# Third group of modulation columns: one-column matmuls on TensorE in place of VectorE's sums

## The chip, the cores and the metric

One Trainium2 chip, all 8 cores. Each core works on its own share of the problem and talks to no other. The metric is the device time of the slowest core in microseconds (us).

## The reference, cut to what matters

A transformer block with adaptive layer norm. x is (4, 1024, 1024), c is (4, 1024), wmod is (1024, 6144).

```python
mod = (silu(c) @ wmod).reshape(4, 6, 1, 1024)
sa, ca, ga, sb, cb, gb = (mod[:, i] for i in range(6))
ga = sign(ga) * maximum(abs(ga), 0.25)          # gb the same
h = layernorm(x) * (1 + ca) + sa                # ca: scale, sa: shift
x = x + ga * attention(h, Wq, Wk, Wv, Wo, bo)   # 16 heads, causal
h = layernorm(x) * (1 + cb) + sb
x = x + gb * ffn(h)                             # linear layer + top-2 LoRA
```

The change concerns the two vectors sa and ca, for the last 256 of their 1024 features.

## The kernel before, in words

Two cores share a batch element; each takes 4 of its 8 query tiles ("own") and needs all 8 tiles for keys and values ("other" are the remaining 4). Activations are kept with features on the partitions, 8 feature tiles k of 128. Products are taken from fp32 values split in a high and a low part (hi x hi, hi x lo, lo x hi), so hT, W and others exist as `_hi` and `_lo`.

The program has a normalisation and first projections, then 8 pairs of heads (attention, with the projections of later pairs between), then the output projection and the feed-forward part. The change lies in the first of these. Its stages:

- x tiles are loaded, their statistics taken on VectorE, and normalised rows xn made (L986, L788). TensorE transposes them (L578).
- The shift and scale columns: silu(c) lies as c_silu[:, k], one column for each of 8 blocks of 128 rows of wmod. wmod's part for sa and ca comes in 16 pieces of 128x1024 (early_w, a ring of 8 buffers), ordered in three groups of feature tiles, MOD_GROUPS: tiles 0 to 3 (pieces 0 to 7), tiles 4 and 5 (pieces 8 to 11), tiles 6 and 7 (pieces 12 to 15). VectorE multiplies each block by c_silu[:, k] and adds it up (early_piece, L997 and L1000, into mod_acc or late_w). TensorE then adds over the partitions with one-column matmuls: weights are 128 columns of the sum, the moving operand is a column of ones, the output one column of psPV (early_columns, L569). ScalarE copies these into mod_cols (mod_columns, L795 and L796).
- 16 steps, FIRST_STEPS: steps 0 to 3 are own tiles 0 to 3, 4 to 7 other tiles 0 to 3, 8 and 9 own tiles 4 and 5, 10 and 11 other tiles 4 and 5, 12 and 13 own tiles 6 and 7, 14 and 15 other tiles 6 and 7. For each, ScalarE applies shift and scale (L825, into "affine", which shares the name Pb), rounds to the high part (L829), and GpSimd subtracts for the low part (L451). TensorE then multiplies (first_projection, L610): 9 matmuls in an own step, 3 in an other step. Steps 0, 8 and 12 are the first that need the columns of their group.

Every engine runs its instructions in the order in which they are written; semaphores alone join them. TensorE's order in this stage is given by the loop at L657: the high products of step i, the transposes in TRANSPOSES_BEHIND[i], the low product of step i, and then the columns of a group where COLUMNS_BEHIND names the step. So the second group's columns stand behind step 6, the third's behind step 10. After step 15 comes the projection of the first V unit (project, L545), and from there the attention.

VectorE, in its order, has the statistics of the other rows, then the sums of the second and third group, then the low part of step 15 (L1017), then the low parts of Q and K (L913, L916).

Of the kernel before, what the change touches and what calls it, by code (L numbers as in the profile page):

```python
# [25 lines left out]
P = 128  # L26
CORES = 8
B, S, E = 4, 1024, 1024
H = 16
D = E // H  # L30
KT = E // P
# [5 lines left out]
HALF = 512  # L37
# [67 lines left out]
EARLY_RING = 8  # L105
# [9 lines left out]
MOD_GROUPS = ((0, 1, 2, 3), (4, 5), (6, 7))  # L115
GROUP_PIECES = (range(0, 8), range(8, 12), range(12, 16))
FIRST_STEPS = tuple((half, k) for tiles in MOD_GROUPS for half in (OWN_HALF, OTHER_HALF) for k in tiles)
COLUMNS_BEHIND = {6: 1, 10: 2}
TRANSPOSES_BEHIND = {3: (0, 1), 4: (2,), 5: (3,), 6: (4,), 7: (5,), 10: (6,), 11: (7,)}
FIRST_Z = {unit: i + 1 for i, unit in enumerate((*HALF_UNITS[0], *HALF_UNITS[1], 4))}  # L120

# [67 lines left out]
def attention_phase(nc, x, c, wearly, wlate, wqkv, wo, w, lb, other_limit, mod_cols, identf, ones, ctxT, Wo, wo_at, ahead,  # L189
# [5 lines left out]
    with ExitStack() as ctx:  # L195
        def sb(name, shape, dt=F32):
            return ctx.enter_context(nc.sbuf_tensor(name, shape, dt))

        def sem(name):
            return ctx.enter_context(nc.semaphore(name))  # L200
# [31 lines left out]
        for g in range(2):  # L232
# [4 lines left out]
        early_w = [nc.alloc_sbuf_tensor_at(f"early_w{i}", [P, E], F32, offset=arena_at + 4 * TT * E + i * 4 * E)  # L237
                   for i in range(EARLY_RING)]
# [3 lines left out]
        ctx_lo = sb("ctx_lo", [D, 2 * P])  # L242
        late_w, acc = sb("late_w", [P, 2, E]), sb("mod_acc", [P, E])

        early_acc = (acc[:, :], late_w[:, 0, 0:HALF], late_w[:, 0, HALF:E])
        first_v_in = late_w[:, 1, :].rearrange("p (k q) -> p k q", q=P)
        affine = Pb.rearrange("p a (b q) -> p (a b) q", q=HALF)
        ident16, mask16 = sb("ident16", [P, P], BF16), sb("mask16", [P, 2 * P], BF16)
# [4 lines left out]
        c_in, c_exp, c_silu = sb("c_in", [P, KT]), sb("c_exp", [P, KT]), sb("c_silu", [P, KT])  # L253
# [4 lines left out]
        def psum(name, shape):  # L258
            return ctx.enter_context(nc.psum_tensor(name, shape, F32))
# [4 lines left out]
        psPV, psZ = psum("psPV", [P, HALF]), psX  # L264
# [8 lines left out]
        early_loaded = [sem(f"early_loaded{i}") for i in range(EARLY_RING)]  # L273
        c_exp_done, silu_chain, silu_ready = sem("c_exp_done"), sem("silu_chain"), sem("silu_ready")
# [3 lines left out]
        early_sum, early_cols, mod_ready, first_v_loaded = (  # L278
            sem("early_sum"), sem("early_cols"), sem("mod_ready"), sem("first_v_loaded"))
# [185 lines left out]
        def _(pe):  # L465
# [96 lines left out]
            def early_columns(group):  # L562

                pe.wait_ge(early_sum, KT * (group + 1))
                if group:

                    pe.wait_ge(mod_ready, 2 * group)
                for i in range(2 * len(MOD_GROUPS[group])):
                    last = pe.matmul(psPV[:, i:i + 1], early_acc[group][:, i * P:(i + 1) * P], ones[:, 0:1], start=True,  # L569
                                     stop=True)  # L570
                last.then_inc(early_cols, 1)

            def transpose_tile(half, k):
                if k == 0:
                    pe.wait_ge(xnorm_act, NORM_ACT * (half + 1))
                    pe.wait_ge(xnorm_dve, (OWN - NORM_ACT) * (half + 1))
                for t in range(OWN):
                    last = pe.transpose(psT[k % 2][:, t * P:(t + 1) * P], xn[:, half * OWN + t, k * P:(k + 1) * P],  # L578
                                        identf[:, :])
                last.then_inc(lnt_done, 1)  # L580

            def own_transposes(k):

                if k >= 2:
                    pe.wait_ge(raw_done, k - 1)
                transpose_tile(OWN_HALF, k)

            def other_transposes(k):

                if k < 2:  # L590
                    pe.wait_ge(raw_done, KT)
                else:
                    pe.wait_ge(lnaff_done, step_of(OTHER_HALF, k - 2) + 1)
                transpose_tile(OTHER_HALF, k)

            def first_projection(i, products):

                half, k = FIRST_STEPS[i]
                if 0 in products:
                    pe.wait_ge(lnhi_done, i + 1)  # L600
                elif i < len(FIRST_STEPS) - 1:
                    pe.wait_ge(lnlo_done, i + 1)
                else:
                    pe.wait_ge(lnlo_last, 1)
                for unit in HALF_UNITS[half]:
                    if i == 0 and 0 in products:
                        pe.wait_ge(w_ready, UNIT_OF[unit][0] + 1)
                    for product in products:
                        weight, moving = projection_operands(unit, k, product)
                        last = pe.matmul(first_bank[unit], weight, moving, start=k == 0 and product == 0,  # L610
                                         stop=k == KT - 1 and product == 1)
                    if k == KT - 1 and 1 in products:
                        last.then_inc(z_done, 1)
# [43 lines left out]
            for i in range(len(FIRST_STEPS)):  # L657
                first_projection(i, HIS_FIRST)
                for k in TRANSPOSES_BEHIND.get(i, ()):
                    other_transposes(k)  # L660
                first_projection(i, LO_SECOND)
                if i in COLUMNS_BEHIND:
                    early_columns(COLUMNS_BEHIND[i])

            for n in range(PAIRS):
                for j in range(SLOTS):
# [198 lines left out]
        def _(dve):  # L865
# [100 lines left out]
            def norm_rows(half):  # L966
                tiles = range(half * OWN, (half + 1) * OWN)
                for t in tiles:
                    dve.wait_ge(x_loaded[t], 16)
                    for part in range(2):  # L970
                        last = dve.bn_stats(st[:, t, 2 * part:2 * part + 2, :].rearrange("p a c -> p (a c)"),
                                            xn[:, t, part * HALF:(part + 1) * HALF])
                last.then_inc(bn_done, 1)
                dve.wait_ge(bn_done, half + 1)
                own = slice(half * OWN, (half + 1) * OWN)
                norm_statistics(dve, stat_step, OWN, st[:, own, :, :], dm[:, own, :], mean[:, own], rstd[:, own],
                                var[:, own], hvar[:, own], rtmp[:, own])
                dve.scalar_tensor_tensor(out=shift[:, own], in0=mean[:, own], scalar=-1.0, in1=rstd[:, own], op0=ALU.mult,
                                         op1=ALU.mult).then_inc(stats_ready, 1)

                dve.wait_ge(stats_ready, half + 1)
                for t in tiles[NORM_ACT:]:
                    dve.tensor_scalar(xn[:, t, :], xn[:, t, :], mean[:, t:t + 1], rstd[:, t:t + 1], ALU.subtract, ALU.mult
                                      ).then_inc(xnorm_dve, 1)

            def early_piece(i):  # L986

                group = 0 if i < 8 else 1 if i < 12 else 2
                columns = 2 * P * len(MOD_GROUPS[group])
                rows = E // columns  # L990
                first = (i - GROUP_PIECES[group][0]) * rows
                dve.wait_ge(early_loaded[i % EARLY_RING], 16 * (i // EARLY_RING + 1))
                for r in range(rows):
                    a, k = early_acc[group], first + r
                    w = early_w[i % EARLY_RING][:, r * columns:(r + 1) * columns]
                    if k == 0:
                        ins = dve.tensor_scalar(a, w, c_silu[:, k:k + 1], None, ALU.mult)  # L997
                    else:
                        dve.wait_ge(early_sum, KT * group + k)
                        ins = dve.scalar_tensor_tensor(out=a, in0=w, scalar=c_silu[:, k:k + 1], in1=a, op0=ALU.mult,  # L1000
                                                       op1=ALU.add)
                    ins.then_inc(early_sum, 1)
# [3 lines left out]
            for i in GROUP_PIECES[0]:  # L1006
                early_piece(i)
# [1 line left out]
            first_w_lo(1, W_in[:, 1, :, :])  # L1009
            first_w_lo(2, first_v_in)  # L1010
            norm_rows(OTHER_HALF)
            for group in (1, 2):
                for i in GROUP_PIECES[group]:
                    early_piece(i)

            dve.wait_ge(lnhi_done, len(FIRST_STEPS))
            dve.tensor_tensor(h_half(1, len(FIRST_STEPS) - 1), affine[:, (len(FIRST_STEPS) - 1) % 4, :],  # L1017
# [560 lines left out]
def program(nc, x, c, wearly, wlate, wqkv, wo, w, lb, bo, bw, gate_b, other_limit, out):  # L1578
    with ExitStack() as ctx:
# [17 lines left out]
        def view(name, shape, dt, offset):  # L1597
# [7 lines left out]
                   for t in range(1, OWN)]  # L1605
# [10 lines left out]

        banks = [ctx.enter_context(nc.psum_tensor(n, [P, f], F32)) for n, f in (("psA", E), ("psB", E), ("psX", HALF))]
        attention_phase(nc, x, c, wearly, wlate, wqkv, wo, w, lb, other_limit, mod_cols, identf, ones, ctxT, Wo, wo_at, ahead,
                        banks)
        feed_forward_phase(nc, x, mod_cols, identf, ones, ctxT, Wo, ahead, regions, banks, w, bo, bw, gate_b, out)  # L1620
# [57 lines left out]
```

## Time and profile before

| | us |
|---|---|
| median of 3 runs | 576.42 |
| lowest and highest | 574.94, 576.93 |
| the profiled execution | 575.23 |
| its span on the slowest core (core 7) | 573.4 |
| spans of all cores | 564.9 to 573.4 |

The time of an execution holds the span of the slowest core and 1.8 us around it. The profile shows core 7; times inside it count from the start of its span. TensorE (PE) is busy for 89% of the span, its weight loads (PEld, which lie beside its matmuls) for 74%, VectorE (DVE) 70%, ScalarE (ACT) 47%, GpSimd (POOL) 22%. Durations of matmuls in the profile include their run through the array, so neighbouring ones overlap: the distance from one start to the next is what one costs in a stream. One written fp32 matmul of one column is two instructions in the trace.

### The profile page before, as it was taken

How to read it: one execution, taken by the hardware profiler on the slowest of the kernel's cores; microseconds unless marked ns; L12 is line 12 of the kernel's file. 1: busy time of each engine (PE TensorE's matmuls, PEld its weight loads, DVE VectorE, ACT ScalarE, POOL GpSimd, SP SyncE). 2: the span in 40 equal slices, each digit the busy share in tenths (PEclk: the TensorE clock that was granted, in tenths of full speed). 3: DMA queues.
4: the chain of work that ended last, by engine and by line, in shares of the span. 5: the costliest groups of instructions: out<-in, count | busy, mean ns of one | idle time of the engine just before them, and what ended most of it. 6: DMA issues, size and time to landing. Idle time of an engine off the chain costs nothing. (4 is left out here: it accounts for less than half of the span.)

```text
span 573.4 us, 7443 instructions; the slowest of 8 cores (564.9 to 573.4 us)
## 1 busy us (share of the span) xinstructions
PE 510.0 (89%) x2712; PEld 427.1 (74%) x2712; DVE 402.0 (70%) x722; ACT 270.9 (47%) x503; POOL 125.0 (22%) x67
## 2 busy tenths in 40 slices
PE   0477789999999999999999999999887959699995
PEld 0365667878888888878888888888665837499995
DVE  3999557756855965974884784675486189878854
ACT  1556645645554654753664573545393144122320
POOL 1034631111110301201111111100079056100220
PEclk9979897999999999999999999999977988899999
DMA  7995043501512332242241150230297070110011
GB/s 210 336 347 170 1 143 123 171 13 66 170 52 73 116 107 73 88 133 75 75 147 63 53 179 1 75 109 2 77 290 276 1 239 1 38 38 1 38 39 71
DMA packets 16292, 61.34 MB, mean 107 GB/s; under 512 B 2304, under 2 KB 2688, under 8 KB 15232
## 3 DMA queue, kind: packets, MB, share of 16 engines
q1 hardware_dynamic: 16256, 60.87, 32.8%
q8 instruction: 22, 0.36, 0.3%
q14 instruction: 14, 0.11, 0.1%
HBM read 54.57 MB, written 2.10 MB: 99 GB/s over the span
## 5 line engine op out<-in xcount | busy, mean ns | idle before, releaser
L545 PE MATMUL psX<-hT_hi,W_hi 128*128 128x512 f32 x280 | 114.9, 410 | 0.7 <-ACT Zs L742 0.7
L545 PE MATMUL psX<-hT_lo,W_hi 128*128 128x512 f32 x280 | 110.6, 395 | 0.0
L545 PE MATMUL psX<-hT_hi,W_lo 128*128 128x512 f32 x280 | 110.3, 394 | 0.0
L445 POOL TENSOR_TENSOR W_lo<-W_in,W_hi 128x1024 fp32r<-128x1024 f32 x21 | 50.1, 2387 | 251.2 <-ACT W_hi L780 251.2
L719 ACT ACTIVATE PT_hi<-psT 128x512 fp32r<-128x512 f32 (+1 forms) x96 | 47.1, 526 | 52.3 <-PE psT L510 51.9
L895 DVE TENSOR_TENSOR PT_lo<-psT,PT_hi 128x512 fp32r<-128x512 f32 (+1 forms) x96 | 54.1, 590 | 12.0 <-ACT PT_hi L719 12.0
L545 PEld LDWEIGHTS psX<-hT_hi,W_lo 128*128 128x128 f32 x280 | 53.0, 189 | 11.2
L545 PEld LDWEIGHTS psX<-hT_hi,W_hi 128*128 128x128 f32 x280 | 53.2, 190 | 9.9 <-ACT Zs L742 1.1
L510 PE MATMUL psT<-identf,Pb 128*128 128x128 f32 x320 | 49.6, 285 | 12.3 <-DVE Pb L887 10.1
L887 DVE TENSOR_SCALAR Pb<-Pb,rinv 128x256 f32<-128x256 f32 (+1 forms) x64 | 59.8, 934 | 0.3
L545 PEld LDWEIGHTS psX<-hT_lo,W_hi 128*128 128x128 f32 x280 | 53.3, 190 | 8.9
L510 PEld LDWEIGHTS psT<-identf,Pb 128*128 128x128 f32 x320 | 37.4, 146 | 20.5 <-DVE Pb L887 13.6
L742 ACT ACTIVATE Zs<-psX 128x512 f32<-128x512 f32 x35 | 20.9, 598 | 63.6 <-PE psX L545 63.6
L529 PE MATMUL psPV<-PT_hi,Vs 128*128 128x256 f32 x192 | 48.2, 287 | 0.3 <-DVE Vs L922 0.3
L877 DVE TENSOR_REDUCE negmax<-psA 128x1 f32<-128x256 f32 (+1 forms) x32 | 22.0, 688 | 35.0 <-PE psA L495 34.5
L530 PE MATMUL psPV<-PT_lo,Vs 128*128 128x256 f32 x192 | 45.9, 285 | 0.0
L877 DVE TENSOR_REDUCE negmax<-psB 128x1 f32<-128x512 f32 (+1 forms) x32 | 30.4, 949 | 21.6 <-PE psB L495 21.5
L938 DVE SCALAR_TENSOR_TENSOR mod_acc<-late_w,c_silu,mod_acc 128x1024 f32<-128x1024 f32 x28 | 38.6, 1378 | 2.1 <-DMA late_w<-in_wlate 2.0
L529 PEld LDWEIGHTS psPV<-PT_hi,Vs 128*128 128x128 f32 x192 | 37.5, 195 | 1.9 <-DVE PT_lo L895 1.3
L530 PEld LDWEIGHTS psPV<-PT_lo,Vs 128*128 128x128 f32 x192 | 37.8, 197 | 0.0
L707 ACT ACTIVATE Pb<-psB,negmax 128x512 f32<-128x512 f32 (+1 forms) x32 | 28.9, 904 | 16.5 <-DVE negmax L877 16.5
L707 ACT ACTIVATE Pb<-psA,negmax 128x256 f32<-128x256 f32 (+1 forms) x32 | 22.1, 692 | 26.3 <-DVE negmax L877 26.3
(264 smaller groups left out, 1036.4 us busy)
## 6 DMA issues: line engine op xcount, KB each, us to landing
late_w<-in_wlate SPq DMA_DIRECT2D x32, 512.0 KB, 4.8
W_in<-in_wqkv SPq DMA_DIRECT2D x23, 512.0 KB, 4.4
early_w<-in_wearly SPq DMA_DIRECT2D x16, 512.0 KB, 17.7
Ww_in<-in_w SPq DMA_DIRECT2D x4, 1160.0 KB, 16.6
xn<-in_x SPq DMA_DIRECT2D x8, 512.0 KB, 14.8
Qx<-Qs SPq DMA_DIRECT2D x16, 256.0 KB, 3.5
Wo_in<-in_wo SPq DMA_DIRECT2D x4, 1024.0 KB, 12.3
xt<-in_x SPq DMA_DIRECT2D x4, 512.0 KB, 10.6
```

Of the source, the lines that this page charges most:

```text
L445: pool.tensor_tensor(out=W[1][:, part, :, :], in0=W_in[:, n % 2, :, :], in1=W[0][:, part, :, :].bitcast(F32), op=ALU.subtract).then_inc(w_ ...
L510: last = pe.transpose(psT[i % 2][:, t * P:(t + 1) * P], Pb[:, u % 2, (k0 + t) * P:(k0 + t + 1) * P], identf[:, :])
L529: pe.matmul(psPV[:, q], v, hi[:, k, q], start=k == 0, stop=False)
L530: last = pe.matmul(psPV[:, q], v, lo[:, k, q], start=False, stop=k == tiles - 1)
L545: last = pe.matmul(out, weight, moving, start=i == 0, stop=i == ZMM - 1)
L707: act.activation(Pb[:, u % 2, 0:width], psS[u % 2][:, 0:width], ACT.Exp, bias=negmax[:, u:u + 1], accum_out=rowsum[:, u:u + 1]).then_inc(e ...
L719: act.activation(hi[:, k0:k0 + nk, q:q + P], psT[i % 2][:, 0:nk * P].rearrange("p (k q) -> p k q", q=P), ACT.Copy).then_inc(pthi_done, 1)
L742: act.activation(Zs[:, :], psZ[:, :] if pair else first_bank[unit], ACT.Copy).then_inc(zs_done, 1)
L877: dve.tensor_reduce(negmax[:, u:u + 1], psS[u % 2][:, 0:key_tiles(u) * P], AX.X, ALU.max, negate=True).then_inc(max_done, 1)
L887: dve.tensor_scalar(Pb[:, u % 2, 0:width], Pb[:, u % 2, 0:width], rinv[:, u:u + 1], None, ALU.mult).then_inc(norm_done, 1)
L895: dve.tensor_tensor(lo[:, k0:k0 + nk, q:q + P], psT[i % 2][:, 0:nk * P].rearrange("p (k q) -> p k q", q=P), hi[:, k0:k0 + nk, q:q + P].bit ...
L938: ins = dve.scalar_tensor_tensor(out=acc[:, :], in0=late_w[:, i % 2, :], scalar=c_silu[:, k:k + 1], in1=acc[:, :], op0=ALU.mult, op1=ALU.add)
```

## The change

The third group's sums leave VectorE. In their place TensorE multiplies each piece directly: for each of the 4 pieces, 2 blocks k and 4 tiles of columns, a one-column fp32 matmul whose weights are the 128x128 block of wmod as it was loaded and whose moving operand is c_silu[:, k]; the 8 blocks are added up in psPV. That is 8 matmuls a piece, 32 in all, where 4 stood before. The pieces stand behind steps 8, 9, 10 and 11. The second group stays as it was.

```diff
--- before.py
+++ after.py
@@ -115,7 +115,8 @@
 MOD_GROUPS = ((0, 1, 2, 3), (4, 5), (6, 7))
 GROUP_PIECES = (range(0, 8), range(8, 12), range(12, 16))
 FIRST_STEPS = tuple((half, k) for tiles in MOD_GROUPS for half in (OWN_HALF, OTHER_HALF) for k in tiles)
-COLUMNS_BEHIND = {6: 1, 10: 2}
+COLUMNS_BEHIND = {6: 1}
+PIECE_BEHIND = {8: 12, 9: 13, 10: 14, 11: 15}
 TRANSPOSES_BEHIND = {3: (0, 1), 4: (2,), 5: (3,), 6: (4,), 7: (5,), 10: (6,), 11: (7,)}
 FIRST_Z = {unit: i + 1 for i, unit in enumerate((*HALF_UNITS[0], *HALF_UNITS[1], 4))}
 
@@ -242,7 +243,7 @@
         ctx_lo = sb("ctx_lo", [D, 2 * P])
         late_w, acc = sb("late_w", [P, 2, E]), sb("mod_acc", [P, E])
 
-        early_acc = (acc[:, :], late_w[:, 0, 0:HALF], late_w[:, 0, HALF:E])
+        early_acc = (acc[:, :], late_w[:, 0, 0:HALF])
         first_v_in = late_w[:, 1, :].rearrange("p (k q) -> p k q", q=P)
         affine = Pb.rearrange("p a (b q) -> p (a b) q", q=HALF)
         ident16, mask16 = sb("ident16", [P, P], BF16), sb("mask16", [P, 2 * P], BF16)
@@ -570,6 +571,25 @@
                                      stop=True)
                 last.then_inc(early_cols, 1)
 
+            def piece_columns(i):
+
+                tiles, first = MOD_GROUPS[2], GROUP_PIECES[2][0]
+                columns = 2 * P * len(tiles)
+                rows = E // columns
+                pe.wait_ge(early_loaded[i % EARLY_RING], 16 * (i // EARLY_RING + 1))
+                if i == first:
+                    pe.wait_ge(silu_ready, 1)
+
+                    pe.wait_ge(mod_ready, 4)
+                for r in range(rows):
+                    k = (i - first) * rows + r
+                    for a in range(2 * len(tiles)):
+                        w = early_w[i % EARLY_RING][:, r * columns + a * P:r * columns + (a + 1) * P]
+                        last = pe.matmul(psPV[:, a:a + 1], w, c_silu[:, k:k + 1], start=k == 0 and a == 0,
+                                         stop=k == KT - 1 and a == 2 * len(tiles) - 1)
+                if i == GROUP_PIECES[2][-1]:
+                    last.then_inc(early_cols, 1)
+
             def transpose_tile(half, k):
                 if k == 0:
                     pe.wait_ge(xnorm_act, NORM_ACT * (half + 1))
@@ -661,6 +681,8 @@
                 first_projection(i, LO_SECOND)
                 if i in COLUMNS_BEHIND:
                     early_columns(COLUMNS_BEHIND[i])
+                if i in PIECE_BEHIND:
+                    piece_columns(PIECE_BEHIND[i])
 
             for n in range(PAIRS):
                 for j in range(SLOTS):
@@ -985,7 +1007,7 @@
 
             def early_piece(i):
 
-                group = 0 if i < 8 else 1 if i < 12 else 2
+                group = 0 if i < 8 else 1
                 columns = 2 * P * len(MOD_GROUPS[group])
                 rows = E // columns
                 first = (i - GROUP_PIECES[group][0]) * rows
@@ -1009,9 +1031,8 @@
             first_w_lo(1, W_in[:, 1, :, :])
             first_w_lo(2, first_v_in)
             norm_rows(OTHER_HALF)
-            for group in (1, 2):
-                for i in GROUP_PIECES[group]:
-                    early_piece(i)
+            for i in GROUP_PIECES[1]:
+                early_piece(i)
 
             dve.wait_ge(lnhi_done, len(FIRST_STEPS))
             dve.tensor_tensor(h_half(1, len(FIRST_STEPS) - 1), affine[:, (len(FIRST_STEPS) - 1) % 4, :],
```

TensorE before, from the end of step 10 to the beginning of step 12 (psPV takes the columns, late_w holds the third group's sums, psT takes transposes, psX, psB and psA projections):

```order
L610 MATMUL psB<-hT_lo,W_hi 128x512 [waits lnlo_done]
L569 MATMUL psPV<-ones,late_w 128x1 [waits mod_ready,early_sum]
L569 MATMUL psPV<-ones,late_w 128x1 x3
L610 MATMUL psB<-hT_hi,W_hi 128x512 [waits lnhi_done]
L610 MATMUL psB<-hT_hi,W_lo 128x512
L578 MATMUL psT<-identf,xn 128x128 [waits lnaff_done]
L578 MATMUL psT<-identf,xn 128x128 x3
L610 MATMUL psB<-hT_lo,W_hi 128x512 [waits lnlo_done]
L610 MATMUL psX<-hT_hi,W_hi 128x512 [waits lnhi_done]
```

TensorE after, the same stretch:

```order
L630 MATMUL psB<-hT_lo,W_hi 128x512 [waits lnlo_done]
L588 MATMUL psPV<-c_silu,early_w_95 128x1 [waits early_loaded6]
L588 MATMUL psPV<-c_silu,early_w_95 128x1 x7
L630 MATMUL psB<-hT_hi,W_hi 128x512 [waits lnhi_done]
L630 MATMUL psB<-hT_hi,W_lo 128x512
L598 MATMUL psT<-identf,xn 128x128 [waits lnaff_done]
L598 MATMUL psT<-identf,xn 128x128 x3
L630 MATMUL psB<-hT_lo,W_hi 128x512 [waits lnlo_done]
L588 MATMUL psPV<-c_silu,early_w_96 128x1 [waits early_loaded7]
L588 MATMUL psPV<-c_silu,early_w_96 128x1 x7
L630 MATMUL psX<-hT_hi,W_hi 128x512 [waits lnhi_done]
```

The wait for VectorE's sum (early_sum) is gone, two groups of 8 columns stand in the place of one of 4, and the last of them stands directly ahead of step 12 with nothing between. Two more such groups stand behind steps 8 and 9.

VectorE before, from the last row of the second group's sums to the low part of step 15:

```order
L1000 SCALAR_TENSOR_TENSOR late_w<-early_w_92,c_silu,late_w 128x512 x2
L997 TENSOR_SCALAR late_w<-early_w_93,c_silu 128x512
L1000 SCALAR_TENSOR_TENSOR late_w<-early_w_93,c_silu,late_w 128x512
L1000 SCALAR_TENSOR_TENSOR late_w<-early_w_94,c_silu,late_w 128x512 x2
L1000 SCALAR_TENSOR_TENSOR late_w<-early_w_95,c_silu,late_w 128x512 x2
L1000 SCALAR_TENSOR_TENSOR late_w<-early_w_96,c_silu,late_w 128x512 x2
L1017 TENSOR_TENSOR hT_lo<-Pb,hT_hi 128x512
```

VectorE after, the same stretch and what follows:

```order
L1022 SCALAR_TENSOR_TENSOR late_w<-early_w_91,c_silu,late_w 128x512 x2
L1022 SCALAR_TENSOR_TENSOR late_w<-early_w_92,c_silu,late_w 128x512 x2
L1038 TENSOR_TENSOR hT_lo<-Pb,hT_hi 128x512
L935 SCALAR_TENSOR_TENSOR Qs_77<-psX,Qs_77 64x512 x2
L938 TENSOR_TENSOR Ks_79<-psB,Ks_79 64x4x128 x4
```

Eight operations are gone; step 15's low part follows the second group directly.

## Rows read from the trace of the kernel before

**Rows 1.** The page: busy time and share, and TensorE's clock in 40 slices

```profile
PE 510.0 (89%) x2712; PEld 427.1 (74%) x2712; DVE 402.0 (70%) x722; ACT 270.9 (47%) x503; POOL 125.0 (22%) x67
...
PEclk9979897999999999999999999999977988899999
```

**Rows 2.** TensorE's waits, 54 to 77: total us, times, longest us

```profile
PE psPV L569 <- DVE late_w L1000: 2.3, 1, 2.3
PE psX L610 <- ACT hT_hi L829: 1.3, 2, 0.7
PE psB L610 <- POOL hT_lo L451: 0.3, 1, 0.3
```

**Rows 3.** TensorE's timeline: start us, us, what, [idle before <- releaser]

```profile
57.43 0.50 PE L610 MATMUL psX<-hT_hi,W_hi 128*128 128x512 f32 x1 [0.69 <-ACT hT_hi L829]
...
61.66 0.39 PE L610 MATMUL psB<-hT_hi,W_hi 128*128 128x512 f32 x1
61.89 0.39 PE L610 MATMUL psB<-hT_hi,W_lo 128*128 128x512 f32 x1
...
62.47 0.47 PE L610 MATMUL psB<-hT_lo,W_hi 128*128 128x512 f32 x1
65.21 1.05 PE L569 MATMUL psPV<-ones,late_w 128*128 128x1 f32 x8 [2.27 <-DVE late_w L1000]
66.13 0.48 PE L610 MATMUL psB<-hT_hi,W_hi 128*128 128x512 f32 x1
...
67.03 0.58 PE L610 MATMUL psB<-hT_lo,W_hi 128*128 128x512 f32 x1
68.19 0.80 PE L610 MATMUL psX<-hT_hi,W_hi 128*128 128x512 f32 x1 [0.58 <-ACT hT_hi L829]
...
76.49 0.39 PE L545 MATMUL psT<-hT_hi,W_hi 128*128 128x512 f32 x1
```

**Rows 4.** VectorE's timeline, the third group's sums and what follows

```profile
54.32 1.48 DVE L997 TENSOR_SCALAR late_w<-early_w,c_silu 128x512 f32<-128x512 f32 x1
55.83 9.32 DVE L1000 SCALAR_TENSOR_TENSOR late_w<-early_w,c_silu,late_w 128x512 f32<-128x512 f32 x7
72.21 0.69 DVE L1017 TENSOR_TENSOR hT_lo<-Pb,hT_hi 128x512 fp32r<-128x512 f32 x1 [7.05 <-ACT hT_hi L829]
```

**Rows 5.** ScalarE's timeline, from the third group's columns to step 12's operand

```profile
66.30 0.17 ACT L795 ACTIVATE mod_cols<-psPV 128x2 f32<-128x2 f32 x1 [4.88 <-PE psPV L569]
...
67.51 0.63 ACT L829 ACTIVATE hT_hi<-Pb 128x512 fp32r<-128x512 f32 x1
```

**Rows 6.** Windows: length, busy us of each engine, clock, DMA share, GB/s

```profile
53.00:55.00 2.00, 1.66 (x11) 1.09 (x9) 2.00 (x2) 0.41 (x1) 2.00 (x2) 1.00 0.00 0
65.20:67.20 2.00, 1.99 (x15) 1.85 (x15) 0.00 (x0) 0.86 (x3) 0.00 (x0) 1.00 0.00 0
68.20:74.00 5.80, 5.80 (x14) 4.54 (x15) 0.69 (x1) 3.88 (x6) 3.86 (x3) 0.50 0.00 0
```

**Rows 7.** Windows around the first group's columns (16 instructions from 31.32 on)

```profile
31.30:33.10 1.80, 1.77 (x16) 1.78 (x16) 1.80 (x2) 1.06 (x1) 0.00 (x0) 1.00 0.98 385
33.20:35.20 2.00, 0.08 (x1) 0.00 (x0) 2.00 (x4) 1.76 (x5) 0.00 (x0) 0.50 0.98 293
```

**Rows 8.** Core 2: TensorE's timeline from the third group's columns to step 12

```profile
62.05 1.87 PE L569 MATMUL psPV<-ones,late_w 128*128 128x1 f32 x8 [2.29 <-DVE late_w L1000]
63.77 0.77 PE L610 MATMUL psB<-hT_hi,W_hi 128*128 128x512 f32 x1
...
66.05 0.63 PE L610 MATMUL psX<-hT_hi,W_hi 128*128 128x512 f32 x1
66.48 0.63 PE L610 MATMUL psX<-hT_hi,W_lo 128*128 128x512 f32 x1
```

**Rows 9.** GpSimd's timeline: the low parts of steps 8 to 11

```profile
57.45 6.37 POOL L451 TENSOR_TENSOR hT_lo<-Pb,hT_hi 128x512 fp32r<-128x512 f32 x4 [1.94 <-ACT hT_hi L829]
```

## The prediction, made before the changed kernel was run

> **What bounds the kernel now.** I read four views, in this order. The page first: TensorE is busy for 89% of the span, and its clock line is full but for a few slices [rows 1]. So a microsecond by which TensorE comes later in the opening stage is a microsecond of the end, unless something behind it has slack. Then the waits of TensorE in the stretch of the change: the longest is the 2.3 us for VectorE's last sum of the third group [rows 2]. Then the timelines. TensorE's says that step 10 begins at 61.66, its last matmul at 62.47, that the four column matmuls begin only at 65.21, and that step 12 begins at 68.19, after 0.58 us more of idling for ScalarE [rows 3]. VectorE's says why: the eight sums of the third group fill 54.32 to 65.15, and after them VectorE has nothing to do until 72.21 [rows 4]. Last the windows, for the clock: TensorE ran step 11 at a granted clock of 1.00 (2.4 GHz) and the steps behind it, from 68.2 to 74.0, at 0.50 (1.2 GHz) [rows 6]. The matmuls of 512 columns start 0.227 us apart at the full level (61.66 to 61.89 is one such distance) and 0.43 at the lower one (66.05 to 66.48 on core 2) [rows 3, 8].
>
> **The change, part by part.** All places are on core 7, the slowest; step 12 beginning at 68.19 and the first matmul of the next phase, at 76.49, are the marks.
>
> 1. Removed from VectorE: eight operations of 512 columns, 1.48 + 9.32 us [rows 4]. None of it was in the way of anything but the columns, since VectorE's next work waits for ScalarE [rows 4]. What goes from the path is the wait: 65.21 less the 62.70 at which step 10's last matmul lets go (62.47 + 0.23), 2.5 us.
>
> 2. Added to TensorE: 4 pieces x 2 k x 4 column tiles = 32 fp32 matmuls of one column, against 4 before. The 4 before are the same operation (128x128 weights, one moving column, two instructions each): they begin at 65.21 and the next matmul at 66.13, 0.92 us, 0.23 each [rows 3]. So 32 take 7.36 us at the full clock, 6.44 more than now. Nothing covers them, because they stand in TensorE's own order. They don't wait for data: DMA share is 0.00 at 53 to 55, so all pieces have landed before 57.43 [rows 6], and ScalarE copies the group-1 columns ahead of step 8's first operand, in its own order. Per instruction that is 0.115 us (8 in 0.92). The Trainium skill, "TensorE: Matmul & The Clock Gate", section "Back-to-back issue gap", states a floor of about 25 ns from one small matmul to the next; by it alone the 64 instructions would be an estimate of 1.6 us, and the whole change a gain, which is the rival of the hidden loads below. The trace does not agree for columns that each load 128x128 weights, and I take the row.
>
> 3. Moved: the third group's last column now stands behind step 11 instead of ahead of it. ScalarE's chain from the columns to step 12's first operand (two copies, affine, rounding) takes 66.13 to 68.19, 2.06 us, on the path [rows 3, 5]; of it 1.13 us was covered by step 11 (66.13 to 67.03 + 0.23). Now step 11 is spent first and TensorE stands still for all 2.06. POOL's low parts of steps 8 to 11 were done by 63.82 [rows 9] and stay ahead.
>
> Laid out from 57.43 at full clock: steps 8 and 9 take 4.23 (to 61.66), step 10 1.04 (to 62.70), step 11 1.13, the columns 7.36, the chain 2.06. Sum 15.82, so step 12 begins at **73.25** instead of 68.19: 5.06 us later. The removed 2.5 us of waiting and the now joined use of the four column matmuls are in this difference.
>
> 4. The clock. From step 12 to 76.49 stand 24 matmuls. At 0.227 they take 5.45; they took 8.30, so the lower level cost 2.85 us before. Does the change take that cost away? The reason for hoping is that the 2.5 us hole goes. The rows speak against it: one-column matmuls didn't hold the clock where the trace has them. At 31.3 to 33.1 TensorE is "busy" 1.77 of 1.80 us with 16 such instructions, and from 33.2 the clock is 0.50 [rows 7]; at 65.2 to 67.2 it is busy 1.99 of 2.00, eight of them such instructions, and the clock falls again [rows 6]. In the new order step 10 begins at 57.43 + 4.23 + 3.68 = 65.34 (two pieces come first), and then step 10, 8 columns, step 11, 8 columns and 2.06 us of standing still follow each other up to 73.25, the two steps being 2.2 of these 7.9 us. I expect the fall before step 12, somewhere in step 11; that place is my choice between the bounds below. On core 2, where the lower level already held there, the four columns took 62.05 to 63.77 (0.43 each) and step 11 63.77 to 66.05 (2.3, against 1.13) [rows 8]. So piece 15 costs 8 x 0.20 = 1.6 us more, half of step 11 0.5, and the steps behind lose about the 2.85 that they lose now. The last cancels against before.
>
> Sum: 5.06 + 1.6 + 0.5 = **+7.2 us**. On the profiled execution's 575.23 that is 582.4; the median of the runs shown is 1.2 above it, so 583.6. Nothing behind takes it back: the next phase, the exchange of Q and the late loads all start from these same projections.
>
> Bounds of the clock term. Below: it never falls from step 8 on; then 73.25 + 5.45 = 78.70 against 76.49, +2.2 us. Above: it falls as step 10 ends (16 columns x 0.20 = 3.2, step 11 1.1) and stays low through all 24 matmuls (4.8): 78.70 + 9.1 = 87.8, +11.3 us.
>
> **The rivals.**
>
> *The clock holds until step 12 or throughout.* For it: 18 dense matmuls of steps 8 and 9 lie close ahead, and the clock didn't fall around the group-1 columns (53 to 55 has 1.00) [rows 6]. Against it: [rows 7]. With the fall at step 12 as now it is +5.1 (581.5), without any +2.2 (578.6). The second has 0.10; the first belongs to the forecast's case.
>
> *A long fall*, +9 to +11.3, 585.4 to 587.7. For it: short dense stretches of 1.1 us at the lower level may not bring the clock back, and the pieces are twice as long there. Against it: two dense steps stand ahead of it. 0.20.
>
> *Faster than before: the loads hide.* In the dense steps a weight load lies beside the matmul ahead of it and costs nothing. If the loads of pieces 12 to 14 were pulled ahead under the dense matmuls, 24 of the 32 columns would cost nearly nothing, 5.5 us less: step 12 at 67.7, 0.5 us before now, and the end 0.5 to 3.4 us early (573.0 to 575.9), the latter if the clock holds too. It decides from 0.16 us for a column without a fall ((7.36 - 2.2) / 32). The Trainium skill, same page, section "Part 2: What happens when you issue a matmul", states that weight loads are pulled ahead of matmuls in flight. For it: the first load of a group may gain so. Against it: in a run of columns each load has only one column of work to lie under, and 0.23 each was measured right between dense matmuls on both sides [rows 3]. 0.05.
>
> *It doesn't do what it says.* Were a piece late or another wait in VectorE's place, the 2.5 us would stay. DMA is idle and the waits are met, so at most 0.02; the time would be above the range's middle.
>
> **How the numbers follow.** Forecast case (fall between step 10's end and step 12, +5 to +9): 0.63; long fall 0.20; no fall 0.10; faster 0.05; other 0.02. The time is the likeliest case's, 583.6. The range takes in both bounds of the clock term, 578.6 to 587.7, with half a microsecond of scatter: 578.0 to 588.2. About 0.3% (1.7 us) is what a measurement of this kernel can tell from no change. Faster by more than that needs the hidden loads and a held clock: 0.04. Within it: 0.05, mostly partly hidden loads. Slower by more: 0.91.
>
> **What would show each step.** Right: on TensorE no wait for VectorE between steps 10 and 11; groups of 16 one-column instructions of about 1.9 us behind steps 8 and 9; a wait for ScalarE of about 2 us ahead of step 12; that step near 74 to 76 us; VectorE idle from about 54.3; a granted clock of 0.50 in step 11 and in steps 12 and 13. Wrong: groups of 16 in well under 1.5 us (the loads hide), or a clock of 1.00 from step 8 to the attention (+2.2 only), or a next phase that begins 7 us late while the end moves much less (slack behind it).

## The result, and the profile after

| | before | after |
|---|---|---|
| median | 575.79 us (4 runs) | 583.21 us (4 runs) |
| ratio after to before | | 1.0121, 95% interval 1.0096 to 1.0147 |
| profiled execution | 575.23 | 583.01 |
| spans of the cores | 564.9 to 573.4 | 571.7 to 581.2 |

The kernel is slower by 1.2%, 5.5 to 8.5 us of 576. The prediction was 583.6. One of the four executions of the kernel after took 612.28 us, with a mean granted clock of 0.87 to 0.92 on four of its cores where the others have 0.96, and every ratio here leaves such executions out.

The page of the kernel after, busy time and TensorE's clock, as in [rows 1]:

```profile
PE 516.5 (89%) x2768; PEld 434.4 (75%) x2768; DVE 389.3 (67%) x714; ACT 270.6 (47%) x503; POOL 123.7 (21%) x67
...
PEclk9979887999999999999999999999977998899999
```

On the slowest core of each (3 here, 7 before) TensorE is busy 6.5 us more than the 510.0 of before and VectorE 12.7 less than its 402.0; the span is 7.8 longer.

The waits of TensorE in the kernel after, from 50 to 90, on its slowest core (core 3):

```profile
PE psX L630 <- ACT hT_hi L851: 2.6, 2, 1.9
PE psB L630 <- POOL hT_lo L452: 1.2, 3, 0.6
```

VectorE has left the list that it led in [rows 2]. What leads now is ScalarE, with 1.9 us ahead of step 12. VectorE itself stands still where its sums were:

```profile
46.59 8.32 DVE L1022 SCALAR_TENSOR_TENSOR late_w<-early_w,c_silu,late_w 128x512 f32<-128x512 f32 x7
79.18 0.69 DVE L1038 TENSOR_TENSOR hT_lo<-Pb,hT_hi 128x512 fp32r<-128x512 f32 x1 [24.27 <-ACT hT_hi L851]
```

It is idle for 24 us, in place of the 7 of [rows 4]. The saving is real, but nothing else on VectorE wanted the time, and where TensorE waited for it TensorE now works itself, for longer.

TensorE's timeline on core 7, a core on which the clock held up to the last column:

```profile
56.35 0.50 PE L630 MATMUL psX<-hT_hi,W_hi 128*128 128x512 f32 x1 [0.68 <-ACT hT_hi L851]
...
58.54 1.84 PE L588 MATMUL psPV<-c_silu,early_w 128*128 128x1 f32 x16
...
62.41 1.84 PE L588 MATMUL psPV<-c_silu,early_w 128*128 128x1 f32 x16
...
65.32 1.84 PE L588 MATMUL psPV<-c_silu,early_w 128*128 128x1 f32 x16
67.02 0.47 PE L630 MATMUL psB<-hT_hi,W_hi 128*128 128x512 f32 x1
67.33 0.40 PE L630 MATMUL psB<-hT_hi,W_lo 128*128 128x512 f32 x1
...
68.24 1.84 PE L588 MATMUL psPV<-c_silu,early_w 128*128 128x1 f32 x16
72.01 0.80 PE L630 MATMUL psX<-hT_hi,W_hi 128*128 128x512 f32 x1 [1.92 <-ACT hT_hi L851]
```

A piece of 8 columns is 16 instructions and takes 1.70 us from its start to the next matmul (65.32 to 67.02); the first dense matmul behind it takes 0.31 to the next start where one in a stream takes 0.23, so a group costs 1.8. Step 12 begins 72.01 - 56.35 = 15.66 us behind step 8; before it was 68.19 - 57.43 = 10.76 [rows 3].

The windows of the same core, around the end of the columns (columns as in [rows 6]):

```profile
66.00:67.80 1.80, 1.80 (x16) 1.66 (x16) 0.00 (x0) 0.00 (x0) 0.00 (x0) 1.00 0.04 9
68.00:71.20 3.20, 2.08 (x19) 1.96 (x17) 0.00 (x0) 1.04 (x3) 0.00 (x0) 1.00 0.00 0
71.40:74.60 3.20, 2.59 (x6) 2.11 (x7) 0.00 (x0) 3.14 (x6) 2.48 (x2) 0.50 0.00 0
```

Here the clock fell while TensorE stood still for ScalarE. On core 6 it fell already in the last piece, at 69.9:

```profile
66.60:69.80 3.20, 3.20 (x27) 3.02 (x27) 0.00 (x0) 0.00 (x0) 0.00 (x0) 1.00 0.02 5
70.00:73.00 3.00, 2.28 (x11) 2.19 (x11) 0.00 (x0) 0.65 (x3) 0.00 (x0) 0.50 0.00 0
```

From 66.6 on TensorE is busy without a gap, mostly with columns, and still goes to 0.50.

For the comparison of all kernels I cut the opening of each core at four marks in TensorE's timeline: the first projection matmul (step 0), the first of step 8, the first of step 12, and the first of the V projection. Means over the 8 cores of one profiled execution, in us:

| kernel | 0 to 8 | 8 to 12 | 12 to V | 0 to V | V to the end |
|---|---|---|---|---|---|
| before | 22.17 | 10.96 | 7.41 | 40.54 | 495.4 |
| after | 22.14 | 16.65 | 7.83 | 46.62 | 495.4 |

The change costs 6.1 us between step 0 and V, 5.7 of them between steps 8 and 12. Behind V the means show nothing taken back and nothing added, as far as their scatter lets one say (494.1 to 497.1 in the ten kernels below). The rest of the distance between the two profiled executions (step 0 began 1.4 us later in this one, at 35.1 against 33.7) lies ahead of everything that was changed; in all ten kernels below step 0 begins at 33.6 to 34.1, so it is scatter. The two slowest cores split their 7.8 us otherwise: 0.1 ahead of step 0, 5.7 from there to V (41.22 on core 7 before, 46.95 on core 3 after) and 2.0 behind V, where the cores of one kernel differ by more than that (491.8 to 498.9 after).

### The profile page after: what moved, and what is told of

Same layout as the page of the kernel before. It is cut to its first block and busy times, and to the rows that moved or that the text cites. A ratio compares the mean times of both kernels' runs of the same rounds, so it can differ in the third digit from the quotient of the medians.

```text
span 581.2 us, 7544 instructions; the slowest of 8 cores (571.7 to 581.2 us)
## 1 busy us (share of the span) xinstructions
PE 516.5 (89%) x2768; PEld 434.4 (75%) x2768; DVE 389.3 (67%) x714; ACT 270.6 (47%) x503; POOL 123.7 (21%) x67
## 5 line engine op out<-in xcount | busy, mean ns | idle before, releaser
L899 DVE TENSOR_REDUCE negmax<-psB 128x1 f32<-128x512 f32 (+1 forms) x32 | 30.4, 949 | 22.1 <-PE psB L496 22.0
L729 ACT ACTIVATE Pb<-psA,negmax 128x256 f32<-128x256 f32 (+1 forms) x32 | 22.1, 690 | 26.3 <-DVE negmax L899 26.3
```

The costliest lines, as they stand in the source:

```text
L729: act.activation(Pb[:, u % 2, 0:width], psS[u % 2][:, 0:width], ACT.Exp, bias=negmax[:, u:u + 1], accum_out=rowsum[:, u:u + 1]).then_inc(e ...
L899: dve.tensor_reduce(negmax[:, u:u + 1], psS[u % 2][:, 0:key_tiles(u) * P], AX.X, ALU.max, negate=True).then_inc(max_done, 1)
```

## The experiments

All are measured by the same marks, in one profiled execution of each kernel. As long as the clock holds, the marks repeat far better than the whole times do: step 0 to 8 has a mean of 22.1 to 22.3 in every kernel, and 8 to 12 differs by 0.02 us among undisturbed cores of the kernel after. The places where the clock falls differ from core to core, and with them the part of a mean that is the clock's. One fall isn't in the profiled execution of the kernel before at all: it comes at 55 to 59, behind the second group's columns, on two cores of the kernel after and on one to three of each kernel below but no_sums and quarter. On such a core it costs 1.3 to 1.6 us between steps 8 and 12 (12.12 in place of 10.79 in before_fill, 11.6 in place of 10.04 in mixed). Core 0 of mixed, ahead of the fall and in it:

```profile
53.00:55.80 2.80, 2.12 (x14) 1.68 (x15) 2.62 (x4) 2.05 (x5) 0.87 (x2) 1.00 0.00 0
56.00:59.20 3.20, 3.20 (x9) 2.55 (x8) 3.06 (x3) 3.10 (x6) 3.11 (x3) 0.50 0.01 3
```

Where a kernel was timed in rounds, the ratio is to the kernel before in the same session. Two words in the edits: warm_up(n) issues n dense matmuls of 512 columns into a bank that nobody reads (they are called fillers here), and the edits that speak of step i stand in the loop over the steps (L657 before).

### What the wait alone was worth

no_sums, an edit of the kernel before:

```diff
-                pe.wait_ge(early_sum, KT * (group + 1))
+                pe.wait_ge(early_sum, KT * (group + 1) if group < 2 else 2 * KT + 1)
...
                 for r in range(rows):
+                    if group == 2 and first + r:
+                        continue
```

> The kernel before with seven of the eight sums of the third group left out on VectorE (so these shift and scale columns hold one block of eight). It shows what the wait was worth when nothing is paid for its removal. Theory: from step 8 to step 12 8.5 us instead of 10.8 (the wait of 2.3 gone), and the clock's fall behind it gone or later, 5.5 to 7 us from step 12 to the V projection instead of 7.4. Rival (something else, POOL's low parts or ScalarE's chain, would hold step 11 or 12 at almost the same time): 10 us or more.

| kernel | 0 to 8 | 8 to 12 | 12 to V | 0 to V |
|---|---|---|---|---|
| no_sums | 22.15 | 8.24 | 5.60 | 35.99 |

Core 2:

```profile
61.20 0.95 PE L569 MATMUL psPV<-ones,late_w 128*128 128x1 f32 x8
...
64.07 0.50 PE L610 MATMUL psX<-hT_hi,W_hi 128*128 128x512 f32 x1 [0.68 <-ACT hT_hi L829]
```

```profile
64.00:69.60 5.60, 5.53 (x24) 4.53 (x25) 1.38 (x2) 5.45 (x10) 3.88 (x3) 1.00 0.00 0
```

The theory's numbers. Taking the wait away for nothing is worth 4.55 us: 2.5 are the wait (10.77 on undisturbed cores before, 8.24 here), 2.0 the clock, which now fell on no core between 35 and 80. The four columns are still there, so in the kernel before they don't bring the fall by themselves. The kernel's time was 569.52 in its one run; the lowest of 25 runs of the kernel before in the same session was 574.33. So the aim was sound, and the trade was 4.55 us of gain for 10.6 us (46.62 - 35.99) of price.

### What a column costs

quarter, an edit of the kernel after:

```diff
-                for r in range(rows):
+                for r in range(rows if i == GROUP_PIECES[2][-1] else 0):
...
-                        last = pe.matmul(psPV[:, a:a + 1], w, c_silu[:, k:k + 1], start=k == 0 and a == 0,
+                        last = pe.matmul(psPV[:, a:a + 1], w, c_silu[:, k:k + 1], start=r == 0 and a == 0,
```

> The kernel after with 24 of its 32 one-column matmuls left out: only the last piece's 8 stay, behind step 11 (so the third group's shift and scale hold a quarter of their sum). Theory (the columns themselves are the cost, 0.21 us each on TensorE's path): 24 x 0.21 = 5.1 us below the kernel after, about 578, and step 12 begins 10.6 us behind step 8 instead of 15.7. Rival (the uncovered wait for ScalarE and the clock's fall are the cost, the columns lie beside weight loads): within 2 us of the kernel after, 581 to 583.

8 to 12 took 10.24 to 10.28 us on all eight cores, against 15.67 of the undisturbed cores of the kernel after: 24 columns cost 5.4 us, 0.226 each with their group's edges. 0 to V is 39.83, 6.8 below the kernel after. The whole times could not say it (ratio to before 1.0006, interval 0.98 to 1.02); the marks do. The rival falls: the columns lie beside nothing. And with 8 columns instead of 32 the clock still fell on all eight cores (12 to V 7.46), at 64.3 to 67.9: on five while TensorE stood still for 1.92 us behind the columns, on three (1, 2 and 4) 0.5 to 1.5 us after step 12 had begun. Core 2:

```profile
62.63 1.84 PE L588 MATMUL psPV<-c_silu,early_w 128*128 128x1 f32 x16
66.39 0.50 PE L630 MATMUL psX<-hT_hi,W_hi 128*128 128x512 f32 x1 [1.92 <-ACT hT_hi L851]
```

half_load, an edit of the kernel after:

```diff
-                        w = early_w[i % EARLY_RING][:, r * columns + a * P:r * columns + (a + 1) * P]
-                        last = pe.matmul(psPV[:, a:a + 1], w, c_silu[:, k:k + 1], start=k == 0 and a == 0,
+                        w = early_w[i % EARLY_RING][:, r * columns + a * P:r * columns + a * P + P // 2]
+                        last = pe.matmul(psPV[0:P // 2, a:a + 1], w, c_silu[:, k:k + 1], start=k == 0 and a == 0,
```

> The kernel after with the same 32 one-column matmuls, but each with 64 columns of weights instead of 128 (so half of the third group's features are left out). Theory (a column's price of 0.21 us is its two weight loads, one after the other): a piece of 8 takes 0.9 instead of 1.70 us, and step 8 to step 12 12.4 to 12.6 instead of 15.7 us at the full clock. Rival (the price is the instructions' own, issue or the run through the array): 1.7 us as before.

Core 0, TensorE's timeline:

```profile
58.19 1.09 PE L588 MATMUL psPV<-c_silu,early_w 128*64 128x1 f32 x16
59.22 0.50 PE L630 MATMUL psX<-hT_hi,W_hi 128*128 128x512 f32 x1
```

A piece takes 1.03 us instead of 1.70 (0.9 was expected), and 8 to 12 is 13.27 to 13.29 on four undisturbed cores instead of 15.67 (12.4 to 12.6 expected). So nearly all of the price is the weight load. Over a whole group the 16 instructions take 106 ns each in the kernel after and 64 here, but that holds the group's edges. Read one by one inside a group, the loads begin 112 ns apart in the kernel after (12 steps from 65.54 to 66.88 on core 7) and 58 ns here (11 steps from 58.42 to 59.06): half the columns of weights take 53 ns off. If a load's price goes with its columns, some 5 of the 112 ns are left for all else; that is an estimate from these two runs. 16 times 58 ns are the 0.9 us of the expectation; what the measured times have over it lies mostly at the edges of the groups, such as the 0.13 us from the last column's start to the next dense matmul. The Trainium skill, "TensorE: Matmul & The Clock Gate", section "LDWEIGHTS (loading the stationary operand)", has a load take its number of columns over 1.2 in ns, 107 for 128. The trace agrees at the full clock. At the lower one it doesn't: 213 ns apart (core 0 of after_fill below, 13 steps from 69.23 to 72.00).

### Covering ScalarE's chain

cover, an edit of the kernel after:

```diff
-PIECE_BEHIND = {8: 12, 9: 13, 10: 14, 11: 15}
+PIECE_BEHIND = {8: (12,), 9: (13, 14), 10: (15,)}
```

> The kernel after with the pieces behind steps 8, 9, 9 and 10 instead of 8 to 11: same work, but step 11 stands between the last column and step 12. Theory (ScalarE's chain of 2 us is on the path only because nothing covers it): step 11's 1.1 us come off, about 582.1, with a wait for ScalarE of 0.9 us ahead of step 12 instead of 1.9. Rival (the clock falls anyway in the thin stretch and takes it back, or falls earlier on more cores): 583 to 584.

pairs, the same with `{8: (12, 13), 9: (14, 15)}`:

> The kernel after with pieces 12 and 13 behind step 8 and 14 and 15 behind step 9: the same 32 columns, and steps 10 and 11 (2.2 us) lie over ScalarE's chain (2.06). Theory: at the full clock step 12 is 13.3 to 13.6 us behind step 8 instead of 15.7, and no wait for ScalarE ahead of it; where the clock falls in the columns, up to 2.5 us more, so 580 us or less. Rival (the fall comes on every core in the 3.4 us of columns and takes all of it back): 15.7 or more, 583.

| kernel | 8 to 12, least | 8 to 12 | 12 to V | 0 to V |
|---|---|---|---|---|
| after | 15.66 | 16.65 | 7.83 | 46.62 |
| cover | 15.72 | 17.21 | 6.38 | 45.67 |
| pairs | 15.26 | 18.52 | 5.83 | 46.44 |

The chain did leave the path: in both kernels TensorE doesn't wait for ScalarE ahead of step 12 on any core (cover was expected to wait 0.9 us, but its step 11 ran at the lower clock and took 2.3). The clock took most or all of the gain back: with more columns in a row it falls earlier, at 60.8 to 67.7, on every core, and then the columns themselves are slow. Core 4 of cover has one group of 16 instructions at the full clock, one of 32 and one of 16 that is twice as long as the first:

```profile
58.29 1.84 PE L588 MATMUL psPV<-c_silu,early_w 128*128 128x1 f32 x16
...
62.14 4.12 PE L588 MATMUL psPV<-c_silu,early_w 128*128 128x1 f32 x32
...
68.40 3.41 PE L588 MATMUL psPV<-c_silu,early_w 128*128 128x1 f32 x16
```

Core 7 of pairs, windows. TensorE is busy all the time, and from 61.4 on at half the clock, through step 9, two pieces and the steps behind:

```profile
58.30:61.20 2.90, 2.90 (x28) 2.90 (x27) 0.00 (x0) 1.75 (x3) 2.80 (x3) 1.00 0.01 3
61.40:66.00 4.60, 4.60 (x14) 3.83 (x15) 0.00 (x0) 0.00 (x0) 0.02 (x1) 0.50 0.00 0
66.30:72.80 6.50, 6.50 (x33) 6.50 (x31) 0.00 (x0) 0.00 (x0) 0.00 (x0) 0.50 0.01 3
```

cover gains 0.95 us in the stretch, near the theory's 1.1, but by another split than it said (0.56 more between 8 and 12, 1.45 less behind), so the nearness is luck. The 0.95 is also less than the difference between its own cores (44.5 to 47.7, and 44.8 to 48.8 in the kernel after). Its whole time is not told apart from the kernel after (ratios to before 1.0111, interval 0.991 to 1.031, against 1.0121). For pairs the rival was right in the stretch: 46.44, where the theory's 580 or less wanted about 3 us less. Its one run took 583.02, but the kernel before took 582.57 in its one run beside it, so the whole time says nothing here.

### Fillers in the holes

after_fill, an edit of the kernel after, and before_fill, an edit of the kernel before:

```diff
                 if i in PIECE_BEHIND:
                     piece_columns(PIECE_BEHIND[i])
+                if i == 11:
+                    warm_up(8)
```

```diff
+                if i == 10:
+                    warm_up(10)
                 if i in COLUMNS_BEHIND:
                     early_columns(COLUMNS_BEHIND[i])
```

> The kernel after with 8 dense matmuls of 512 columns into an unused bank behind the last piece, where TensorE stands still for ScalarE (1.9 us). Theory (the clock falls on most cores for the standing still together with the columns): the fall ahead of step 12 goes on most cores, steps 12 to 15 take 5.5 us instead of 7 to 8.4, about 581. Rival (the one-column matmuls alone bring the fall): it still falls, 583.

> The kernel before with 10 dense matmuls of 512 columns into an unused bank between step 10 and the third group's columns, where TensorE waits 2.3 us for VectorE. Theory (that hole is what lowers the clock behind it): steps 12 to 15 at the full clock, 5.5 instead of 8.3 us, about 573. Rival (the one-column matmuls and the short steps alone bring the fall): it still falls, 575.8; the fillers themselves cost nothing, as they lie in the wait.

| kernel | 8 to 12 | 12 to V | 0 to V | ratio to before |
|---|---|---|---|---|
| after_fill | 18.82 | 5.99 | 46.95 | 1.014 (1.003 to 1.026) |
| before_fill | 10.96 | 6.20 | 39.30 | 0.994 (0.983 to 1.005) |

In the kernel before, the filler works on most cores: on five the clock held from the fillers up to V (12 to V 5.6), on three it fell as step 12 began. 1.24 us of the stretch are gained in the mean, although one core (4) had a fall at 55 that the kernel before hasn't. The whole time alone couldn't say it, as the interval of the ratio holds 1. Core 5 of before_fill, its fillers and the stretch from step 12 to V:

```profile
62.65 2.47 PE L618 MATMUL psA<-W_hi 128*128 128x512 f32 x10
65.08 1.05 PE L569 MATMUL psPV<-ones,late_w 128*128 128x1 f32 x8
```

```profile
68.10:73.60 5.50, 5.50 (x24) 4.49 (x25) 1.46 (x3) 5.34 (x9) 3.87 (x3) 1.00 0.00 0
```

In the kernel after, it doesn't work: on seven of eight cores the clock fell at 65.6 to 69.2, ahead of the fillers' place, in step 11 or in the last piece. Then the fillers run at 0.43 each and are themselves late; what they save behind step 12 they cost ahead of it. Core 5 of after_fill:

```profile
64.00:67.00 3.00, 3.00 (x26) 2.83 (x26) 0.00 (x0) 0.00 (x0) 0.00 (x0) 1.00 0.02 5
67.20:70.00 2.80, 2.80 (x12) 2.40 (x12) 0.00 (x0) 0.00 (x0) 0.00 (x0) 0.50 0.00 0
```

The one core without a fall (core 4) shows what the clock alone is worth here: 0 to V 43.12 instead of 46.62, so even a clock held from step 8 on leaves the kernel after 2.6 us behind the mean of the kernel before. In the kernel after, whose order up to the last column is the same, the clock fell in step 11 or the last piece on only three cores (1, 4 and 6); the two together, 10 of 16, are the better measure.

fill_all is before_fill with fillers in three more places (5 ahead of the first group's columns, 8 behind them, 2 behind step 11):

> The kernel before with dense matmuls into an unused bank in four places where TensorE waits in this stage: 5 more ahead of the first group's columns, 8 behind them, 10 ahead of the third group's, 2 behind step 11. Theory (the falls of the clock at about 31 and 66 come from holes filled with nothing or with one-column matmuls): neither fall is seen on most cores, step 0 to step 8 is 20 us instead of 22.1 or its holes take over, step 12 to V 5.6; 572 or a little below. Rival (steps 0 to 8 wait for the other rows' statistics and rows on VectorE and ScalarE anyway): step 0 to 8 stays at 22.1, about 574.

0 to 8 stayed at 22.25: the rival. The fall at 29 to 35, which every kernel without these fillers shows on every core, was gone, and the work at 33 to 37 ran at the full clock, but then TensorE only waited longer for the other rows (from 41 to 44 it did nothing on core 0) and the clock fell there:

```profile
33.00:37.00 4.00, 4.00 (x18) 3.20 (x18) 3.96 (x8) 3.76 (x6) 3.79 (x4) 1.00 0.99 341
41.00:44.00 3.00, 0.00 (x0) 0.00 (x0) 2.82 (x8) 2.37 (x2) 0.00 (x0) 1.00 1.04 341
44.30:47.00 2.70, 2.70 (x11) 2.42 (x10) 2.41 (x5) 1.83 (x3) 0.35 (x1) 0.50 1.07 352
```

From step 12 to V the theory held: 5.60 us on all eight cores, where before_fill had it on five. Between steps 8 and 12 the mean is 11.28, as three cores had the fall at 56 to 59. 0 to V is 39.12, the ratio 0.990 (0.983 to 0.997).

### A split between the two

mixed, an edit of the kernel before: VectorE sums pieces 12 to 14, TensorE multiplies piece 15 behind step 9 and adds the 4 columns of the sum behind step 10 into the same psPV columns.

```diff
+PIECE_BEHIND = {9: 15}
...
-                pe.wait_ge(early_sum, KT * (group + 1))
+                pe.wait_ge(early_sum, KT * (group + 1) if group < 2 else KT * 3 - 2)
...
-            for group in (1, 2):
-                for i in GROUP_PIECES[group]:
-                    early_piece(i)
+            for i in (*GROUP_PIECES[1], *GROUP_PIECES[2][:-1]):
+                early_piece(i)
```

> Between the two kernels: VectorE keeps six of the third group's eight sums, TensorE multiplies the last piece alone (8 columns, behind step 9) and adds the 4 columns of the sum behind step 10. Theory (TensorE pays 0.21 us a column, VectorE's last two sums 2.7 us of its wait): piece 1.7 us earlier work, columns at 64.4 instead of 65.2, step 12 0.9 us earlier than before, 9.9 us from step 8; and fewer falls of the clock, as the hole shrinks to 0: about 574 to 575. Rival (the clock's fall comes as well through the one-column matmuls): 576.

Core 2 of mixed, TensorE's timeline:

```profile
60.12 1.84 PE L586 MATMUL psPV<-c_silu,early_w 128*128 128x1 f32 x16
63.04 0.95 PE L570 MATMUL psPV<-ones,late_w 128*128 128x1 f32 x8
65.91 0.50 PE L625 MATMUL psX<-hT_hi,W_hi 128*128 128x512 f32 x1 [0.68 <-ACT hT_hi L846]
```

No wait for VectorE is left, and 8 columns are paid for it. 8 to 12 is 10.02 to 10.08 on four cores (9.9 expected, 10.76 before), 12 to V 5.65 in the mean instead of 7.41, 0 to V 38.43: 2.1 us less than before. Of these 0.7 are the path (10.77 to 10.04 on undisturbed cores) and 1.3 the clock: it gave back the 2.0 us that it cost before, and took 0.6, by a fall at 56 to 57 on three cores (8 to 12 is 11.6 there) and one at 66 on a fourth. So on four cores the falls are gone, as the theory hoped, and on four one is left in another place. The ratio to before is 0.990, interval 0.985 to 0.995, from 8 executions. It beats both kernels; from fill_all its ratio can't be told apart.

mixed_fill, mixed with 5 and 8 fillers around the first group's columns and 3 behind step 11:

> The kernel mixed with dense matmuls into an unused bank: 5 more ahead of the first group's columns, 8 behind them, 3 behind step 11. Theory: the step 12 of mixed, with the clock held: 9.9 us from step 8 to 12 and 5.6 from there to V; 1 us below the one with fillers alone. Rival (no fall to hold, since the thin stretch of columns and short steps brings it whatever stands in the last hole): as mixed.

0 to V 38.87, ratio 0.991 (0.983 to 0.999): as mixed, the rival's time. The reason is another than the rival's: 12 to V was at 5.6 to 5.9 on every core without the fillers already, so they had nothing to hold there. The falls that are left (at 55 to 57 on two cores, at 64 to 65 on three) come ahead of their place behind step 11.

## Why the prediction came out where it did

**The bound and the view of it** held. The opening stage's delay went to the end undiminished: V to the end is 495.4 in both.

**Step 1, what is removed,** held: the wait for VectorE is gone, and VectorE's idle time grew to 24 us with nobody served.

**Step 2, the price of a column,** held: 7.36 us for 32; measured from quarter and after, 0.226 each, 7.2. It was read from 4 columns behind step 10 before.

**Step 3, the lost cover,** held: 1.92 us of waiting for ScalarE, and 2.07 from the end of the columns to step 12 (69.94 to 72.01 on core 7; 2.06 was said). Steps 8 to 12 at the full clock: 15.82 forecast, 15.66 to 15.68 measured on the four cores 0, 2, 5 and 7.

**Step 4, the clock,** is where a term was mis-sized. The prediction put the fall "before step 12, somewhere in step 11", at 2.1 us ahead of step 12, with the loss behind it unchanged. One core did so (core 4, 18.10 us from step 8 to 12, 2.4 over the undisturbed 15.67). On cores 1 and 6 the fall came a little later, in the last piece, and on the other five only while TensorE stood still or as step 12 began. Two cores (3 and 6) had another fall at 56 to 58, behind the second group's columns, around which the prediction had read no fall and counted on none [rows 6]. The mean is 1.0 us ahead of step 12 (16.65 - 15.67) and 0.4 more than before behind it, 1.4 in place of 2.1. The reading behind it, that one-column matmuls don't hold the clock though TensorE counts as busy, holds for long runs of them: core 6 above, after_fill and pairs show it with no gap at all. For the kernel before it was wrong. There the prediction read the fall behind the four columns as theirs [rows 6], but with the same four columns and no hole ahead of them the clock held on all eight cores (no_sums), and with the hole filled on five (before_fill). So the hole was the greater part of that fall, and taking it away would have given the clock back, had not 32 columns and 1.92 us of standing still come in its place.

**The sum.** +7.2 was forecast for core 7; the stretch shows +6.1 in the mean over cores (4.9 for columns and chain at the full clock, 15.67 - 10.77, against 5.06; 1.4 for the clock; less the 0.2 that before had of it between steps 8 and 12, 10.96 - 10.77). On core 7 alone, the forecast's core, the stretch grew by 5.0 (41.22 to 46.20), as the clock fell there only after the last column. The median moved by 7.4. About 1 us of the closeness of 583.6 to 583.21 is therefore luck: the clock term was too large, and the profiled execution has its missing part where the change has nothing to do with it, in a later start of most cores and behind V on the slowest. The interval of the ratio, 5.5 to 8.5 us, holds both 7.2 and 7.4.

**The rivals.** The loads do not hide: quarter and half_load. A clock held throughout would have given +2.2, as was said: the one core of after_fill takes 21.23 us from step 8 to V (15.64 + 5.59), and core 7 before took 19.06. The long fall did come, but in pairs (up to 21.5 us from step 8 to 12), not in the kernel after.

Open: on which core and in which execution the clock falls. The same order of instructions gave a fall in step 11 or the last piece on 3 of 8 cores in one kernel and on 7 of 8 in another, and the fall at 55 to 59 comes and goes with no change near it. No run here settles it.

## What to carry to other kernels

Work moved to the bound engine to end one of its waits must be shorter than that wait. Here 2.5 us of waiting (4.55 with the clock) was bought with 32 pairs of weight loads at 0.226 us. A quarter of the move, 8 of 32 columns, with VectorE keeping the rest, made a kernel that beats both. A one-column fp32 matmul costs little more than its two weight loads. When another engine needs a small result of TensorE for its next operand, leave dense matmuls to run meanwhile; but look at the clock before packing the one-column matmuls together for that.

## What the runs showed of the hardware that was not expected

- TensorE can be busy for 3.2 us without a gap and go to 0.50 (core 6 of the kernel after, 66.6 to 69.8, then 0.50), when most of it is one-column matmuls. In pairs it stayed there for 11 us of work with hardly a gap (61.4 to 72.8).
- At the lower clock a group of 16 one-column instructions takes twice as long, 3.41 against 1.84 us (cover, core 4), although its price is the loading of weights: the loads begin 213 ns apart instead of 112.
- Fillers at the right place are worth more than half of the split: before_fill gains 1.24 us of the stretch, against 2.1 for mixed, by running 10 matmuls whose results nobody reads.
- Four one-column matmuls between dense ones, with no hole ahead, left the clock at 1.00 on all eight cores (no_sums). The same four behind a wait of 2.3 us were followed by a fall on all eight (before).
